# Last head pair of an attention layer normalized and projected in two halves, across two feed-forward units

## The edit

In pair 7 the spread, the multiplication into Z and the projection are each done in two halves, tiles 0 and 2 and then tiles 1 and 3. The second half of the spread goes to a bank of its own, and so does the second half of the projection of pair 7. The projection of pair 6 now stands ahead of the spread of pair 7 in PE's queue. Unit 1 adds two banks to X (`add_out(1)`, then the new `add_last(1)`) where it added one; unit 0 still adds one.

```diff
-        def spread_bank(i):
+        def spread_bank(i, c=0):
-            return bM[:, 0, :] if i == NP - 2 else bT
+            return bM[:, 0, :] if i == NP - 2 else (bT, bS[:, 0, :])[c]
+        def out_bank(i, c=0):
+            return bS[:, 1, :] if (i, c) == (NP - 1, 1) else bO
...
-            def spread(i):
+            def spread(i, c=0, tiles=range(TT)):
                 pe.wait_ge(recip_done, i + 1)
-                for t in range(TT):
-                    last = nc.tensor.matmul(spread_bank(i)[:, t * P:(t + 1) * P], SPREAD[:, t, :], RDC[i % 2][:],
+                for t in tiles:
+                    last = nc.tensor.matmul(spread_bank(i, c)[:, t * P:(t + 1) * P], SPREAD[:, t, :], RDC[i % 2][:],
                                             start=True, stop=True)
...
-            def out_product(i):
-                pe.wait_ge(z_done, i + 1)
+            def out_product(i, c=0, tiles=range(TT)):
+                pe.wait_ge(z_done, i + c + 1)
+                to = out_bank(i, c)
+                for t in tiles:
+                    last = nc.tensor.matmul(to[:, t * P:(t + 1) * P], Z[i % 2][:, t * P:(t + 1) * P], WO[:, i, :],
...
-            spread(NP - 1)
             out_product(NP - 2)
-            out_product(NP - 1)
+            for c in range(FU):
+                spread(NP - 1, c, range(c, TT, FU))
+            for c in range(FU):
+                out_product(NP - 1, c, range(c, TT, FU))
...
+            def normalize_last(c):
+                i, r = NP - 1, (NP - 1) % 2
+                columns_of = lambda x: x.rearrange("p (t n) -> p t n", t=TT)[:, tiles_of(c), :]
+                dve.wait_ge(den_spread, i - NP + 3 + c)
+                if c == 0:
+                    dve.wait_ge(z_copied, i + 1)
+                nc.vector.tensor_tensor(columns_of(Z[r]), columns_of(Z[r]), columns_of(spread_bank(i, c)), ALU.mult)\
+                    .then_inc(z_done, 1)
...
+            def add_last(c):
+                dve.wait_ge(wo_done, NP + c)
+                dve.wait_ge(x_added, c + 1)
+                to = X[:, tiles_of(c), :]
+                nc.vector.tensor_tensor(to, out_bank(NP - 1, c).rearrange("p (t n) -> p t n", t=TT)[:, tiles_of(c), :], to, ALU.add)\
+                    .then_inc(x_added, 1)
...
-            normalize_z(NP - 1)
+            for c in range(FU):
+                normalize_last(c)
             for c in range(FU):
                 add_out(c)
-                dve.wait_ge(x_added, c + 1)
+                if c > 0:
+                    add_last(c)
+                dve.wait_ge(x_added, 2 * c + 1)
                 unit_statistics(c, F.stats, F.stats_done)
                 if c > 0:
                     norm_h(1, c - 1)
```

More of the change, by code:

```diff
@@ L996, in denominators @@
                 last.then_inc(den_done, 1)
-            def spread(i):
+            def spread(i, c=0, tiles=range(TT)):
                 pe.wait_ge(recip_done, i + 1)
-                for t in range(TT):
-                    last = nc.tensor.matmul(spread_bank(i)[:, t * P:(t + 1) * P], SPREAD[:, t, :], RDC[i % 2][:],
+                for t in tiles:
+                    last = nc.tensor.matmul(spread_bank(i, c)[:, t * P:(t + 1) * P], SPREAD[:, t, :], RDC[i % 2][:],
                                             start=True, stop=True)
                 last.then_inc(den_spread, 1)
-            def out_product(i):
-                pe.wait_ge(z_done, i + 1)
-                for t in range(TT):
-                    last = nc.tensor.matmul(bO[:, t * P:(t + 1) * P], Z[i % 2][:, t * P:(t + 1) * P], WO[:, i, :],
-                                            start=(i == 0 and t == 0), stop=(i == NP - 1), skip_group_check=True)
+            def out_product(i, c=0, tiles=range(TT)):
[3 more added lines that the diff above has]
+                    last = nc.tensor.matmul(to[:, t * P:(t + 1) * P], Z[i % 2][:, t * P:(t + 1) * P], WO[:, i, :],
+                                            start=(t == 0 and i == 0 or c > 0 and t == c), stop=(i == NP - 1),
+                                            skip_group_check=True)
                 last.then_inc(wo_done, 1)
```

## The program it belongs to

```python
x = L0_attn_a_x                                   # (8, 512, 128) f32
x = x + attn_a(layernorm(x))                      # 16 heads of 8
x = x + ffn(layernorm(x))
x = x + attn_b(layernorm(x))                      # 16 heads of 64, causal over 512 tokens
x = x + ffn(layernorm(x))

def attn_b(r):
    q, k, v = (einsum('bsd,hda->bhsa', r, W) + b for W, b in ((Wq, bq), (Wk, bk), (Wv, bv)))
    s = where(causal, einsum('bhsa,bhta->bhst', q, k) / 8, -1e5)
    z = einsum('bhst,bhta->bhsa', softmax(s), v)
    return einsum('bsa,had->bsd', z, Wo) + bo     # z of all heads

def ffn(x):
    h = layernorm(x) * gamma + beta
    return x + 0.5 * (silu(h @ w1 + b1) @ w2 + b2)
```

## Baseline

| what | before |
|---|---|
| median of 3 runs | 224.02 us (223.87 to 224.55) |
| the profiled execution's own time | 225.33 us |
| its span, slowest core (core 2) | 223.6 us |
| spans of the 8 cores | 221.1 to 223.6 us |
| mean granted TensorE clock, core 2 / the others | 0.991 / 0.999 to 1.000 |
| PE busy | 207.2 us, 93% |
| DVE busy | 137.2 us, 61% |
| ACT busy | 124.7 us, 56% |
| POOL busy | 107.0 us, 48% |

### Its profile

The page is one execution under the profiler, slowest core; times in us unless marked ns, Lnnn a source line. Parts: engine busy times, 40 slices in busy tenths (PEclk is TensorE's granted clock), DMA queues, the critical chain, the costliest instruction groups (busy, mean ns, idle before and its releaser), DMA issues.

```text
span 223.6 us, 4857 instructions; the slowest of 8 cores (221.1 to 223.6 us)
## 1 busy us (share of the span) xinstructions
PE 207.2 (93%) x1799; PEld 140.2 (63%) x1799; DVE 137.2 (61%) x296; ACT 124.7 (56%) x247; POOL 107.0 (48%) x161
## 2 busy tenths in 40 slices
PE   6598989899999999998899999999999999988995
PEld 6467656464464544546876766576677776664984
DVE  2667888996988766301845736474846557335561
ACT  2127797585776766877186555654535355435071
POOL 8457069999960003900441062827355462821261
PEclk9969999999999999999999999999999999999999
DMA  6899502010012000000000000624334252600001
GB/s 120 228 287 293 206 3 50 0 34 13 3 33 49 3 4 0 1 3 3 0 0 3 0 0 8 41 17 34 25 26 32 18 42 13 42 3 3 1 3 47
DMA packets 9512, 9.45 MB, mean 42 GB/s; under 512 B 1296, under 2 KB 7440, under 8 KB 9360
## 3 DMA queue, kind: packets, MB, share of 16 engines
q1 hardware_dynamic: 9488, 9.13, 22.9%
HBM read 6.31 MB, written 0.26 MB: 29 GB/s over the span
## 4 chain that ended last, share of the span: by engine, by line
PE 45%; POOL 17%; issue 16%; ACT 4%; DVE 3%; POOLq 0%; ACTq 0%
PE bank L772 7%; PE bank L734 7%; POOL a_probs L610 6%; PE bank L781 6%; POOL a_probs L602 6%; POOL a_probs L594 4%; PE bank L860 2%; PE bank L973 2%; PE bank L1009 1%; PE bank L883 1%; PE bank L984 1%; PE bank L1001 1%; PE bank L722 1%; PE bank L689 1%; PE bank L680 1%
## 5 line engine op out<-in xcount | busy, mean ns | idle before, releaser
L1420 DVE TENSOR_REDUCE a_neg_max<-bank 128x1 f32<-128x512 f32 x64 | 41.3, 684 | 8.6 <-PE bank L734 8.2
L1203 ACT ACTIVATE a_probs<-bank 128x512 f32<-128x512 f32 x64 | 35.5, 600 | 15.1 <-PE bank L772 14.0
L1268 ACT ACTIVATE a_probs<-bank 128x1024 f32<-128x1024 f32 (+1 forms) x24 | 22.0, 951 | 20.6 <-PE bank L973 19.9
L594 POOL TENSOR_SCALAR_AFFINE_SELECT a_probs<-a_probs 128x256 f32<-128x256 f32 (+1 forms) x24 | 11.3, 486 | 45.5 <-ACT a_probs L1268 45.5
L565 POOL TENSOR_TENSOR f_rstd<-f_var,minus_half 128x2 f32<-128x2 f32 x8 | 5.5, 706 | 42.3 <-DVE f_var L1464 42.3
L1538 DVE TENSOR_REDUCE a_neg_max<-bank 128x2 f32<-128x768 f32 (+1 forms) x16 | 17.5, 1092 | 8.3 <-PE bank L941 7.7
L984 PE MATMUL bank<-a_probs,x_all 128*64 128x512 f32 (+3 forms) x128 | 20.8, 445 | 0.0
L781 PE MATMUL bank<-a_probs,a_v_stack 128*32 128x512 f32 x128 | 17.9, 604 | 0.7 <-ACT a_probs L1203 0.7
L740 PE MATMUL bank<-a_select 128*128 128x256 f32 x109 | 17.6, 289 | 0.0
L740 PEld LDWEIGHTS bank<-a_select 128*128 128x128 f32 x109 | 15.8, 190 | 2.5 <-issue 1.7
L1253 ACT ACTIVATE b_q<-bank,later_consts 128x512 fp32r<-128x512 f32 x10 | 6.9, 688 | 14.5 <-PE bank L907 14.3
(11 more groups left out here) (203 smaller groups left out, 514.5 us busy)
## 6 DMA issues: line engine op xcount, KB each, us to landing
x_all<-in_x_all SPq DMA_DIRECT2D x3, 512.0 KB, 10.3
a_probs<-b_recip_den SPq DMA_DIRECT2D x48, 32.0 KB, 3.4
b_raw<-in_wqk_b SPq DMA_DIRECT2D x1, 1024.0 KB, 12.7
wide_consts<-in_wide SPq DMA_DIRECT2D x1, 704.0 KB, 12.4
x_all<-in_x_all SPq DMA_DIRECT2D x2, 256.0 KB, 4.4
fc_q<-in_fc_q SPq DMA_DIRECT2D x2, 256.0 KB, 12.1
b_raw<-in_wv_b SPq DMA_DIRECT2D x1, 512.0 KB, 11.0
b_wo<-in_wo SPq DMA_DIRECT2D x1, 512.0 KB, 11.7
```

The costliest lines, as they stand in the source:

```text
L594: last = nc.gpsimd.affine_select(out=to, in_=to, compare_op=ALU.is_ge, fill=0.0, base=0, pattern=[[0, 4 // len(blocks)], [1, P]], channel_ ...
L1203: nc.scalar.activation(PR[kt][:, p, :], score_bank(n)[:], ACT.Exp, scale=SCALE_A).then_inc(exp_done, 1)
L1268: nc.scalar.activation(to, src, ACT.Exp, scale=SCALE_B).then_inc(b_exp, 1)
L1420: nc.vector.tensor_reduce(NMW[g % 2][:, qt, 32 * p:32 * p + 1], pM[n % 3][:], AX.X, ALU.max, negate=True)\
```

## A guess before measuring

The chain from pair 7's denominators to turn_h was taken to bound the kernel's end. The first addition to X 1.28 us earlier, less 0.44 for unit 1's extra addition, puts norm_h 0.84 earlier: 223.2 us, range 222.7 to 223.7.

## On the chip

Run time stayed within half a per cent, down by 0.36%.

| | before | after |
|---|---|---|
| median of 12 runs each | 224.35 us | 223.59 us |
| ratio to before, 95% interval | | 0.9964 (0.9948 to 0.9980) |
| profiled execution: own time | 225.33 us | 223.23 us |
| its span, slowest core | 223.6 us | 221.5 us |
| spans of the 8 cores | 221.1 to 223.6 us | 220.1 to 221.5 us |

A forecast was written before the change was run, and what follows sets the result against it.

The forecast's parts named there:

- Its chain: Kernel's end: pair 7's denominators, reciprocal, spread, multiplication into Z, projection, addition to X, statistics, norm_h, turn_h; nothing beside it hides a gain.
- The moved projection: Pair 6's projection, put first in PE's queue, fits the 1.08 us idle time, removing about 1.1 us behind the reciprocal.
- hidden the multiplication into Z: Behind the last spread: pair 6's projection had hidden DVE's multiplication, which now shows, in halves; first half ends at 207.6.
- The second addition: DVE, ahead of norm_h: unit 1's new addition to X costs 0.44 us in all, so norm_h comes 0.84 earlier.
- The 0.44: DVE, behind unit 1's additions: 0.42 us for the new 256-column addition and a handover, delaying norm_h.
- The fillers: PE, ahead of turn_h: 24 fillers taking 3.11 us start about 0.7 us earlier and end just as norm_h does.
- The milder miss: Each half's handover costs 0.2 us more than counted and the fillers hold turn_h back: 223.6 us.
- The feared loss of clock: Last layer: handover gaps in PE lower core 2's granted clock, matmuls take several us more, about 227 us; slower: chance 0.05.

## Review

### Why the prediction was right

**The main cause: PE's idle time while the last reciprocal ran was filled with the projection of pair 6, and the chain behind the reciprocal, which then ran over the multiplication into Z, was shortened by working in halves.** With only the first the kernel gained 0.00 us in the stretch from the start of the last reciprocal to that of turn_h, with only the second 0.21, with both 0.78. The forecast was 223.2 us against 224.02, a gain of 0.8 us; measured were 223.59 against 224.35 us, ratio 0.9964 (0.9948 to 0.9980), 0.8 us as well. Its chain held but for two details told below (the multiplication wasn't wholly hidden before, and norm_h had waited for a root), and the sizes of its terms were off by up to 0.1 us.

**The moved projection costs nothing where it now stands.** It was forecast to fit into PE's wait of 1.08 us for the reciprocal. It does: its matmuls take 1.16 us, the first beginning 0.14 us ahead of the reciprocal, and the spread of pair 7 starts 1.01 us after the reciprocal's start both before and after.

**Moving the projection alone is worth nothing.** The forecast said that it had hidden the multiplication into Z. That holds but for about 0.2 us: pair 7's projection began only when the multiplication had ended, with 0.34 us between two weight loads that otherwise start 0.11 apart. So the chain reciprocal, spread, multiplication, projection of pair 7 already ended last, and pair 6's projection lay beside it. With only the order changed the kernel took 224.36 us (ratio 0.9991, 0.9970 to 1.0012). PE's wait of 1.08 us for the reciprocal was gone, and one of 0.85 us for the multiplication had come in its place. The addition to X began 4.22 us after the reciprocal's start, as before.

**The halves alone are worth little.** With the halves and the old order the kernel took 224.38 us (ratio 0.9997, 0.9977 to 1.0018). The stretch, 7.20 us before, was 6.99 with the halves alone, 7.20 with the order alone, and 6.42 with both. With the halves alone DVE no longer holds PE up, but PE's own queue (spread, pair 6, pair 7) is then what ends last, and the first addition to X comes 0.67 us earlier instead of 1.23.

**What the halves do.** With both parts in place each step of the chain is waited for by half. The first half multiplication starts 0.52 us earlier after the reciprocal (1.76 us instead of 2.28), as it waits for half the spread. From there to pair 7's projection it takes 0.26 us less (0.48 instead of 0.74), and from there to the first addition to X 0.45 less (0.75 instead of 1.20). These make the 1.23 us. The first half of Z is multiplied while PE spreads the second half, and the second while PE projects the first. DVE pays for it with two instructions, 0.87 us in all, in place of one of 0.69. The Trainium skill, "VectorE: DVE Perf Modes", section "The TRN2 errata — SBUF-src ops pay a fixed extra latency per instruction", gives an fp32 tensor_tensor addition of N columns (N + 151) / 0.96 ns, with 691 ns measured for 512 columns; for 256 an estimate by this formula is 424. The trace agrees: 0.69 us for the multiplication with 512 columns and 0.42 for the addition with 256, each with one operand in PSUM. The second half multiplication runs beside PE's first half of the projection, so the extra cost doesn't lengthen the chain.

**The second addition was seen, and its net cost was near the forecast by two errors that nearly cancel.** The forecast let the first addition start 1.28 us earlier and took back 0.44 at norm_h. Measured were 1.23 and 0.47: from the first addition to norm_h it takes 2.79 us where it took 2.32. The end of the first half of the projection came near 3.0 us after the reciprocal's start, not 2.9, since four matmuls end 0.72 us after they start, not 0.68. So norm_h came 0.76 us earlier, not 0.84 (and turn_h 0.78). The 0.44 had been 0.42 for the addition and 0.02 for a handover. On DVE the addition cost 0.53: it waits for the addition ahead of it, whose result it reads, and starts 0.10 us after its end, and the statistics began 0.98 us after unit 1's first addition where it had been 0.45. Of this about 0.06 fell into a wait that norm_h had before: it began 0.03 us after the end of the first of POOL's roots (211.98, 211.95), and after the change 0.51 us after it (209.85, 209.34), held by DVE's own queue alone. That norm_h had waited for the root is read from these times; no run changed the root.

**The bank of its own for the second half of the projection gives no gain.** The prediction gave it no term of its own, but its two numbers held it: the addition starts earlier by half a projection, and DVE has one addition more. With both halves in one bank, unit 0 waiting for both and no second addition, the kernel took 223.62 us, beside 223.42 for the whole change on the same chip, and the stretch was 6.42 us with either.

**The fillers didn't hold turn_h back.** They were forecast to start 0.7 us earlier and to end just as norm_h does. They started 3.15 us after the reciprocal's start instead of 3.94, and PE still waited 0.16 us for norm_h's output at the end, 0.15 before. The milder miss that was feared, 223.6 us by handovers of 0.2 us and by the fillers, did not come. That the measured median is at that value says nothing for it: the kernel before also measured 0.33 us higher than in its first three runs (224.35 against 224.02).

**The feared loss of clock did not come either.** In the last layer the granted clock was 1.00 before and after, the higher level of 2.4 GHz, and from turn_h to the last addition it took 8.29 us in both. So the 0.78 us reach the last addition undiminished. The fear rested on core 2's average of 0.991 before, and that has its place elsewhere: its granted clock was 0.50 to 0.52 from 12 to 15 us of the span, the lower level of 1.2 GHz, and 1.00 from 20 us to the last addition to X. The forecast's price of this rival, several us, is shown by no run.

### What to carry to other kernels

Before moving work off a critical engine into an idle gap, look at what ends last where it stands: here the step behind it already waited for a multiplication of another engine, and moving it alone gained 0.00 us. Splitting the hidden step so that its neighbours on the critical engine cover it made the move pay, 0.78 us for both where the two alone add up to 0.21. Two chains of nearly the same length ran side by side here, and the new order shortened only PE's, the halves mostly the other. Splitting further for overlap can cancel itself when the join needs an extra instruction on the same chain: 0.44 us earlier and 0.47 us longer.

The Trainium skill, "PSUM — Partial Sum Buffer", section "PSUM bank collisions raise a hardware error", says that two engines must not touch one bank in the same partitions at once, even at different columns. That is why an addition that reads one half while PE writes the other needs a second bank; no run here tried it without. Waiting for both halves instead, in one bank, cost nothing here.

### What the runs showed that was not expected

- The stretch is the same on all eight cores within 0.02 us in every run, while the cores start it at times 2.5 us apart (202.90 to 205.44 us before). A change of 0.78 us is plain in such a stretch on each core, where the interval of the ratio leaves it anywhere from 0.4 to 1.2 us.
- In the kernel before, the projection of pair 7 was held up at its start although the list of waits shows no wait there: the same sixteen matmuls took 2.17 us there and 1.95 us where Z came in halves. The starts of the weight loads show it: 0.34 us apart at that place on each of four cores read (0, 2, 3 and 7), and at most 0.12 apart with the halves alone. Pair 7's projection was thus already waiting for the multiplication, and no work taken out ahead of it could bring it forward.
- The one addition that waits for the addition ahead of it started 0.10 us after that one's end. The statistics, which also wait for the addition ahead of them, started 0.03 to 0.04 us after its end. Why the two differ stays open.
